# A transformer stack on one core: VectorE's small operands in a PSUM bank, fewer GpSimd steps, the mean square apart from the projection, new orders

### What does this kernel compute?

```python
x = x + attn_a(layernorm(x))   # x: (4, 2048, 256), float32
x = x + ffn(layernorm(x))
x = x + attn_b(layernorm(x))
x = x + ffn(layernorm(x))

# attn_a: 16 heads, a linear recurrence along the 2048 tokens
S = lam * S + k v_t;  o_t = q S            # per head
o = o * rsqrt(mean(o*o) + 1e-6) * norm_weight;  return o @ o_w.T

# attn_b: x_in = layer_norm(x, ln_w, ln_b); 16 heads of 64, softmax over the 4 sequences of a token
scores = einsum('ibnd,jbnd->ijbn', q, k) / 16
return x + einsum('ijbn,jbnd->ibnd', softmax(scores, axis=1), v) @ w_out.T

# ffn: base product plus one of four low-rank experts
proj = l2norm(x @ Wp.T + bp);  lw = softmax(proj @ l2norm(sim) * exp(temp))
ret = where(arange(4) == argmax(lw), lw, 0)     # the first maximum alone
return x @ W.T + sum_e ret[e] * (x @ Wd[e].T) @ Wu[e].T
```

### What does the change do?

- The bank `small` now holds only small operands of VectorE: the softmax maximum and inverse sum, the router's maximum, and mean and variance of two of the four layer norms. The router's product goes to bank 1 of `tp`, the sums of squares to bank 0.
- VectorE makes the router's comparisons itself, beside the maximum; GpSimd keeps three products of the choice. The double layer norm in front of attention b takes three GpSimd steps where it took nine. ScalarE's scaling of the squares in two layer norms goes to GpSimd.
- The sums of squares are a function of their own, later than the projection.
- The order within a slot is new on all four engines, and so is the map of projection groups to PSUM banks. Some functions move across the slot's border, among them the router's product and gate of the first feed-forward layer.

```diff
-        SM = [sb(f"SM{h}", [P, S, HH]) for h in range(2)]
-        SI = [sb(f"SI{h}", [P, S, HH]) for h in range(2)]
...
-        rest_ps = small[:, 0:S * REST].rearrange("p (s r) -> p s r", s=S)
-        ssq_ps = small[:, 340:340 + S]
+        rest_ps = tp[:, 1, 0:S * REST].rearrange("p (s r) -> p s r", s=S)
+        ssq_ps = tp[:, 0, 0:S]
+        SM = [small[:, 344 + 32 * h:376 + 32 * h].rearrange("p (i g) -> p i g", i=S) for h in range(2)]
+        SI = [small[:, 408 + 32 * h:440 + 32 * h].rearrange("p (i g) -> p i g", i=S) for h in range(2)]
+        router_max = [small[:, 472 + S * k:472 + S * (k + 1)] for k in range(2)]
+        MV = {k: small[:, 480 + S * k:480 + S * (k + 2)].rearrange("p (s a) -> p s a", s=S) for k in (0, 2)}
...
-        QKV_BANK = (0, 1, 2, 2, 1, 2, 1, 2, 0, 1, 0, 1, 0, 2, 0, 1, 1, 0, 0, 2)
+        QKV_BANK = (2, 1, 0, 0, 0, 2, 1, 0, 1, 2, 1, 0, 1, 0, 2, 1, 2, 0, 2, 1)
...
+            def sum_squares():
+
+                for s in range(S):
+                    mm = pe.matmul(ssq_ps[:, s:s + 1], YSQ[:, 0, s * P:(s + 1) * P], ones[:, 0:1],
+                                   start=True, stop=True)
+                mm.then_inc(squares_totalled, 1)
+
             def project():
 
-                for s in range(S):
-                    pe.matmul(ssq_ps[:, s:s + 1], YSQ[:, 0, s * P:(s + 1) * P], ones[:, 0:1],
-                              start=True, stop=True)
                 for s in range(S):
...
@@ TensorE, slot @@
+                if on[2]:
+                    wait(xT_ready[0], 2)
+                    rest(0)
+                if on[1]:
+                    wait(qkv_kept[4], 1)
+                    qkv_group(par, 7)
+                if on[0]:
+                    wait(pv_added[1], 0, 1)
+                    wait(rest_kept[0], 2)
+                    ends(tp1_users, 1)
+                    o_transposes(1, 1)
...
+                    wait(hg_ready[0], 2)
+                    wait(oT_kept[1], 0, 2)
+                    gate_T(0)
+                if on[1]:
+                    wait(qkv_kept[7], 1)
+                    qkv_group(par, 11)
                 if on[2]:
                     wait(hgT_kept[0], 2)
                     up(0)
...
+                if on[3]:
+                    wait(squares_summed, 3)
+                    wait(xT_ready[1], 0)
+                    ends(tp0_users, 6)
+                    sum_squares()
+                if on[0]:
+                    wait(xT_ready[1], 0)
+                    rest(1)
...
+                if on[1]:
+                    wait(rest_kept[1], 0)
+                    o_transposes(0, 1)
...
+                if on[1]:
                     wait(ms_ready, 3)
+                    o_transposes(0, 2)
...
@@ ScalarE @@
-            def variance(wait, at, src, k):
+            def variance(src, k):
 
                 for s in range(S):
-                    a = act.activation(junk_rows[:, s, :], src[:, s, :], ACT.Square, bias=NM[k][:, s:s + 1],
-                                       accum_out=MV[k][:, s, 1:2])
-                a.then_inc(ln_squares[k], 1)
-                wait(ln_squares[k], at)
-                act.activation(VE[k][:, :], MV[k][:, :, 1], ACT.Identity, scale=1.0 / D, bias=eps[:, 0:1]
-                               ).then_inc(ln_var[k], 1)
+                    a = act.activation(junk_rows[:, s, :], src[:, s, :], ACT.Square,
+                                       bias=NM[k][:, s:s + 1], accum_out=MS1[k][:, s, 1:2])
+                a.then_inc(ln_var[k], 1)
...
-                    wait(s_ready[0], 1)
-                    softmax_exp(0)
...
                 if on[2]:
                     wait(hgT_done[0], 2)
                     keep_gT(0)
                     if t == -1:
                         high_weights()
...
+                if on[1]:
+                    wait(s_ready[0], 1)
+                    softmax_exp(0)
...
@@ GpSimd @@
             def row_scale(k):
+                if k > 0:
+                    link(pool.tensor_scalar(VE[k][:, :], MS1[k][:, :, 1], 1.0 / D, LN_EPS, ALU.mult, ALU.add))
...
-                d, cu, ne = g["d"], g["cu"], g["ne"]
-                pool.tensor_scalar(g["eq"][:, :, :], d[:, :, :], 0.0, None, ALU.is_ge)
-                pool.tensor_scalar(ne[:, :, :], d[:, :, 1:3], 0.0, None, ALU.is_lt)
-                link(pool.tensor_scalar(cu[:, :, 1:2], d[:, :, 0:1], 0.0, None, ALU.is_lt))
-                link(pool.tensor_tensor(cu[:, :, 2:3], cu[:, :, 1:2], ne[:, :, 0:1], ALU.mult))
-                link(pool.tensor_tensor(cu[:, :, 3:4], cu[:, :, 2:3], ne[:, :, 1:2], ALU.mult))
+                cu = g["cu"]
+                link(pool.tensor_tensor(cu[:, :, 2:3], cu[:, :, 1:2], cu[:, :, 2:3], ALU.mult))
+                link(pool.tensor_tensor(cu[:, :, 3:4], cu[:, :, 2:3], cu[:, :, 3:4], ALU.mult))
...
             def attn_b_scales():
 
-                link(pool.tensor_tensor(RS[2][:, :], VE[2][:, :], m_half[:, :], ALU.pow))
-                link(pool.tensor_tensor(NR_[2][:, :], NM[2][:, :], RS[2][:, :], ALU.mult))
-                link(pool.tensor_scalar(R1P[:, :], RS[2][:, :], 1.0, None, ALU.add))
-                link(pool.tensor_tensor(B1[:, :], MV[2][:, :, 1], RS[2][:, :], ALU.mult))
-                link(pool.tensor_tensor(B2[:, :], B1[:, :], RS[2][:, :], ALU.mult))
-                link(pool.tensor_scalar(B3[:, :], B2[:, :], LN_EPS, None, ALU.add))
-                link(pool.tensor_tensor(B1[:, :], B3[:, :], m_half[:, :], ALU.pow))
-                link(pool.tensor_tensor(R12[:, :], RS[2][:, :], B1[:, :], ALU.mult))
-                pool.tensor_tensor(NR12[:, :], NM[2][:, :], R12[:, :], ALU.mult).then_inc(ln_scale[2], 1)
+                link(pool.tensor_tensor(RS2[:, :, :], VE2[:, :, :],
+                                        m_half[:, None, :].broadcast_to([P, 2, S]), ALU.pow))
+                pool.tensor_scalar(R1P[:, :], RS2[:, 0, :], 1.0, None, ALU.add)
+                pool.tensor_tensor(NR2[:, :, :], NM[2][:, None, :].broadcast_to([P, 2, S]), RS2[:, :, :],
+                                   ALU.mult).then_inc(ln_scale[2], 1)
...
@@ VectorE @@
-                mark(dve.tensor_scalar(NM[k][:, :], MV[k][:, :, 0], -1.0, None, ALU.mult))
-                dve.tensor_scalar(VE[k][:, :], MV[k][:, :, 1], LN_EPS, None, ALU.add
-                                  ).then_inc(ln_var[k], 1)
+                dve.tensor_scalar(NM[k][:, :], MV[k][:, :, 0], -1.0, None, ALU.mult)
+                if k == 0:
+                    dve.tensor_scalar(VE[0][:, :], MV[0][:, :, 1], LN_EPS, None, ALU.add).then_inc(ln_var[0], 1)
+                else:
+
+                    dve.tensor_scalar(VE2[:, 0, :], MV[2][:, :, 1], LN_EPS, None, ALU.add)
+                    dve.tensor_scalar(VE2[:, 1, :], MV[2][:, :, 1], 1.0 + LN_EPS, LN_EPS * LN_EPS,
+                                      ALU.mult, ALU.add).then_inc(ln_var[2], 1)
...
             def maximum(k):
-                link(dve.tensor_reduce(G[k]["m"][:, :], G[k]["lg"][:, :, :], AX.X, ALU.max))
-                dve.tensor_tensor(G[k]["d"][:, :, :], G[k]["lg"][:, :, :],
-                                  G[k]["m"][:, :, None].broadcast_to([P, S, NE]), ALU.subtract
-                                  ).then_inc(d_ready[k], 1)
+                link(dve.tensor_reduce(router_max[k], G[k]["lg"][:, :, :], AX.X, ALU.max))
+                top = router_max[k][:, :, None]
+                dve.tensor_tensor(G[k]["eq"][:, :, :], G[k]["lg"][:, :, :], top.broadcast_to([P, S, NE]), ALU.is_ge)
+                dve.tensor_tensor(G[k]["cu"][:, :, 1:NE], G[k]["lg"][:, :, 0:NE - 1],
+                                  top.broadcast_to([P, S, NE - 1]), ALU.is_lt)
+                dve.tensor_tensor(G[k]["d"][:, :, :], G[k]["lg"][:, :, :], top.broadcast_to([P, S, NE]),
+                                  ALU.subtract).then_inc(d_ready[k], 1)
```

More of the change, by code:

```diff
@@ L480, in slot @@
                 on = stages(t)
+                if on[2]:
+                    wait(xT_ready[0], 2)
+                    rest(0)
                 if on[1]:
-                    wait(qkv_kept[12], 1)
-                    qkv_group(par, 14)
+                    wait(qkv_kept[4], 1)
[6 more added lines that the diff above has]
+                if on[1]:
+                    wait(qkv_kept[6], 1)
+                    qkv_group(par, 8)
+                    value_of_key_0()
+                if on[0]:
+                    wait(pv_added[1], 0, 2)
+                    ends(tp0_users, 0)
+                    o_transposes(1, 2)
+                if on[1]:
+                    qkv_group(par, 9)
+                if on[2]:
+                    wait(res_ready, 1)
+                    base(0)
+                    wait(hg_ready[0], 2)
[4 more added lines that the diff above has]
+                    qkv_group(par, 11)
                 if on[2]:
@@ L496, in slot @@
                     wait(ffn_added[0], 2)
-                    ends(acc_users, 0)
+                    ends(acc_users, 2)
                     out_project(0)
                 if on[1]:
```

(220 more changed lines are left out.)

168 lines of the change are left out of this document (47 added, 121 removed).

### What did one profiled run look like?

One profiled execution on the slowest core, in us unless ns is written; L12 is line 12 of the kernel. 1 busy time (PEld: TensorE's weight loads), 2 busy tenths in 40 slices (PEclk: granted clock), 3 DMA queues, 4 the chain that ended last, 5 costly groups with the idle time before them and its releaser, 6 DMA issues.

```text
span 1178.6 us, 18938 instructions
## 1 busy us (share of the span) xinstructions
PE 1068.9 (91%) x6762; PEld 779.0 (66%) x6762; DVE 948.8 (81%) x1553; ACT 578.9 (49%) x1449; POOL 908.7 (77%) x1131
## 2 busy tenths in 40 slices
PE   2549799999999999999999999999999999999974
PEld 2435467776776767776776767776776767766663
DVE  3247899898989899898979898898979798797721
ACT  1335354636364654636364654636373755544312
POOL 1244878889788878889788878789787978788662
PEclk9769899999999999999999999999999999999986
DMA  6000000100000000100000000100000000000000
GB/s 244 1 0 19 1 18 2 36 1 19 19 18 18 18 18 0 36 0 18 18 18 18 18 18 0 36 0 18 18 18 19 18 19 2 18 1 20 1 18 18
DMA packets 20024, 23.51 MB, mean 20 GB/s; under 512 B 1693, under 2 KB 18698, under 8 KB 19850
## 3 DMA queue, kind: packets, MB, share of 16 engines
q1 hardware_dynamic: 19978, 22.91, 5.9%
HBM read 14.52 MB, written 8.39 MB: 19 GB/s over the span
## 4 chain that ended last, share of the span: by engine, by line
DVE 37%; PE 31%; POOL 12%; issue 12%; ACT 7%; DMA 0%; SPq 0%; DVEq 0%; POOLq 0%; ACTq 0%
PE qkv_ps L393 9%; DVE QK L1294 7%; PE acc L459 6%; DVE SC L1301 6%; DVE OT_LO L1278 4%; PE acc L413 4%; POOL PV L949 4%; DVE Y L1225 4%; DVE BS L1203 3%; PE small L421 3%; PE tp L402 3%; DVE SD L1310 3%; POOL XL L987 2%; DVE NM L1208 2%; PE tp L451 2%
## 5 line engine op out<-in xcount | busy, mean ns | idle before, releaser
L949 POOL TENSOR_TENSOR PV<-V,PR 128x1536 f32<-128x1536 f32 x128 | 352.7, 2761 | 11.8 <-DVE PR L1318 11.8
L1294 DVE TENSOR_TENSOR QK<-K,qkv_ps 128x1536 f32<-128x1536 f32 x128 | 222.4, 1748 | 4.6 <-PE qkv_ps L393 1.8
L1301 DVE TENSOR_REDUCE SC<-QK 128x24 f32<-128x1536 f32 x128 | 221.5, 1741 | 0.7
L710 ACT ACTIVATE OT_HI<-tp 128x512 f16<-128x512 f32 x128 | 75.1, 587 | 232.2 <-PE tp L451 232.2
L957 POOL TENSOR_TENSOR PV<-PV 128x512 f32<-128x512 f32 x128 | 162.8, 1273 | 5.0
L393 PE MATMUL qkv_ps<-W_HI,DHI 128*128 128x512 f16 x384 | 146.2, 381 | 1.1 <-DVE QK L1294 0.8
L393 PE MATMUL qkv_ps<-W_HI,DLO 128*128 128x512 f16 x384 | 146.1, 381 | 0.0
L393 PE MATMUL qkv_ps<-W_LO,DHI 128*128 128x512 f16 x384 | 146.1, 380 | 0.0
L459 PE MATMUL acc<-W_OUT_HI,OT_HI 128*128 128x256 f16 x512 | 140.4, 274 | 2.5 <-DVE OT_LO L1278 2.4
L451 PE MATMUL tp<-identity,PV 128*128 128x128 f32 x1024 | 135.3, 276 | 7.5 <-DVE carry L1229 3.5
L459 PE MATMUL acc<-W_OUT_LO,OT_HI 128*128 128x256 f16 x512 | 140.2, 274 | 0.0
(11 more groups left out here) (152 smaller groups left out, 2256.6 us busy)
## 6 DMA issues: line engine op xcount, KB each, us to landing
X<-in_x SPq DMA_DIRECT2D x16, 512.0 KB, 3.9
out_x<-X SPq DMA_DIRECT2D x16, 512.0 KB, 2.9
PV<-in_w_qkvT SPq DMA_DIRECT2D x3, 1024.0 KB, 10.7
FFN<-in_w_v SPq DMA_DIRECT2D x1, 1024.0 KB, 4.8
V<-in_w_outT SPq DMA_DIRECT2D x1, 768.0 KB, 6.6
W_FFN<-in_w_ffnT SPq DMA_DIRECT2D x1, 335.0 KB, 3.5
WO_A<-in_o_wT SPq DMA_DIRECT2D x1, 256.0 KB, 2.8
V<-in_w_outT SPq DMA_DIRECT2D x1, 256.0 KB, 6.7
```

What stands on the lines that cost most here:

```text
L710: act.activation(OT_HI[:, S * h:S * h + S, i * P:(i + 1) * P], tp[:, (S * h + i) % 2, :].rearrange("p (q n) -> p q n", q=NF // 2), ACT.Cop ...
L949: pool.tensor_tensor(PV[:, i, :, :].rearrange("p j (g d) -> p j g d", g=HH), V[h][:, :, :].rearrange("p j (g d) -> p j g d", g=HH), PR[h][ ...
L1294: dve.tensor_tensor(QK[i % 2][:, :, :], K[h][:, :, :], qkv_ps[QKV_BANK[g]][:, None, :].broadcast_to([P, NKEY, FH]), ALU.mult).then_inc(qkv ...
L1301: summed[i % 2] = mark(dve.tensor_reduce(SC[h][:, i, 1:4, :], QK[i % 2][:, :, :].rearrange("p j (g d) -> p j g d", g=HH), AX.X, ALU.add))
```

### What were the times without the change?

| | |
|---|---|
| median of 3 runs | 1182.16 us (1182.02 to 1182.46) |
| the profiled execution | 1180.43 us, span 1178.6 us |
| TensorE matmul busy | 1068.9 us (91%) |
| VectorE busy | 948.8 us (81%) |
| GpSimd busy | 908.7 us (77%) |
| ScalarE busy | 578.9 us (49%) |
| the chain that ended last | VectorE 37%, TensorE 31%, GpSimd 12%, issue 12%, ScalarE 7% |

### What was expected?

The prediction took TensorE to bound the steady state; 19 us from its waits over 16 blocks plus 3 us from filling and draining gave 1182 - 22 = 1160 us, range 1142 to 1180 us.

### Faster or slower?

Run time went up by 0.80%.

The changed kernel takes 1192.04 us (median of 4 runs, 1189.45 to 1192.95) against 1182.17 us before: ratio 1.0080, 95% interval 1.0062 to 1.0097. It is slower by 9.9 us. The profiled execution took 1191.84 us, with a span of 1190.0 us against 1178.6 us.

The account below looks back on a forecast made before the run.

Parts of the forecast that it names:

- 19 us over 16 blocks: Steady-state slots: 1.2 us of TensorE's waits per slot expected to go, which over 16 blocks is 19 us.
- TensorE bounds the steady state and only its waits can be had: Steady state: TensorE busy 64.85 of 66.60 us; VectorE (59.60) and GpSimd (56.41) matter only through waits they cause.
- the 1.75 us taken from a stretch of 66.60 us: TensorE in about one slot: at most some 1.75 us per slot can be had, as it is busy 64.85 us.
- the two small VectorE instructions: Negated mean (2148 ns), softmax maximum's subtraction (1584 ns): PSUM operands give VectorE about 2 x 2.0 and 2 x 1.2 us per slot.
- 1.2 us of TensorE's waits per slot would go: TensorE, each slot: 0.8 us for the gate, plus part of the waits for the scan and the low halves.
- The wait for the gate's copy: TensorE idles 6.4 us in eight slots for ScalarE's copy of the gate's transpose; 0.8 us per slot expected to go.
- The way named to a slower result: TensorE waits for VectorE's readers in the transposes' two banks: three 1 us waits per slot, 1211 us; slower 0.14.
- the filling and draining slots would give 3 us more: Slots that fill and drain the pipeline, where VectorE is nearer the path: may give 3 us more.

### Why was the prediction wrong?

The forecast was 1160 us; the changed kernel took 1192.04 us, the kernel before 1182.17 us. The main cause of the slowdown is one new wait on TensorE in every plain slot (one without the instruction fetch told below), made by the new order and the new map of projection groups to PSUM banks, which no run separates. At the start of a slot TensorE makes the router's product; VectorE keeps that first (0.50 us), then sums (1.74 us) and multiplies (1.75 us), and only the last frees the PSUM bank that TensorE's projection group 8 needs. TensorE has too little to do in between and idles 1.88 us. Moving three pieces of TensorE's work (the product for the first key's value, a set of transposes and group 9) ahead of group 8, with all else as changed, gave 1159.7 us, where the changed kernel took 1192.04 us and the kernel before 1181 to 1182 us. The twelve slots in the middle of the run fell from 804.1 to 779.2 us; 6.2 us of these 24.9 us are instruction fetches that this run did not have either, so that about 18.7 us, or 1.6 us per slot, are the wait. The rest of the gain lies in the slots that fill and drain the pipeline. The fetches are a second, smaller cause: in a run without them and with the wait, the twelve slots still took 797.9 us, against 792.1 us before the change.

That 1159.7 us equals the forecast is in part luck. Against the kernel before, the twelve slots gave 12.9 us, 1.1 us each, where the forecast had 19 us over 16 blocks, and filling and draining gave 9.2 us, where it had 3 us.

Point by point:

- **That TensorE bounds the steady state and only its waits can be had** was right. VectorE lost 67 us of busy time and GpSimd 42 us over the kernel, and the time rose with TensorE's waits. What could be had was a little less than the 1.75 us taken from a stretch of 66.60 us: slots took 65.9 to 66.2 us, and the old waits came to 12.3 us in eight slots, 1.5 us each.
- **That the two small VectorE instructions (the negated mean and the subtraction of the softmax maximum) run long beside GpSimd's products and stop doing so with an operand in PSUM** was right: 2148 to 162 ns and 1584 to 288 ns. With the operands put back in SBUF, all else as changed, they took 695 and 948 ns, a plain slot 67.06 instead of 66.52 us, and the kernel 1203.85 us. The Trainium skill, on the page "SBUF — State Buffer", section "Who interferes with whom", says that VectorE and GpSimd share one port pair as an exclusive lock: a copy or a tensor_scalar in a two-port mode contends for it, whoever issues first holds it for the whole instruction, and a VectorE instruction with two SBUF inputs contends with a GpSimd instruction that reads SBUF. The trace agrees: the instructions with a PSUM operand became short, and the copy of the scan's last column, which stayed in SBUF, rose to 2726 ns and ended at the border of two GpSimd products, as these rows of the timeline after show (516.63 and half of 5.48 is 519.37, 516.72 and 2.69 is 519.41).

```profile
516.63 5.48 POOL L955 TENSOR_TENSOR PV<-V,PR 128x1536 f32<-128x1536 f32 x2
...
516.72 2.69 DVE L1237 COPY carry<-Y 128x8 f32<-128x8 f32 x1
```

- **That 1.2 us of TensorE's waits per slot would go** was right for the old waits: 12.3 us in eight slots fell to 1.9 us, 1.3 us per slot. The wait for the gate's copy, 6.4 us, went wholly.
- **That they would go without replacement** is the step that failed: "Of TensorE's 1.75 us I expect 1.2 us to go" was put into the sum as if the new order had no waits of its own. It had one of 1.88 us per plain slot. The forecast did price new waits as a way to a slower time, but in another place (next point). A plain slot rose from about 66.0 to 66.52 us instead of falling to 64.8 us.
- **The way named to a slower result**, new waits for readers of the router's product and the sums of squares in the transposes' banks, is not what happened. In the timeline after, the transposes that wait for the kept router product start without a gap (427.42 us, right behind the projection group that began at 426.13 us). The wait that came hangs on the same VectorE instruction, but through VectorE's order and a projection bank.
- **Not foreseen at all**: in two of the slots TensorE waited about 2 us for its own instructions after the branch back to the loop's start, and ran at the 1.2 GHz level for a while after the idle time; these slots took 69.5 and 70.0 us. The branch back itself took 4.43 and 4.90 us there, and 0.25 us or less in the other passes. With 188 instructions put ahead of the loop both were plain again and twelve slots took 6.2 us less, though the whole kernel took 1201.28 us because of the 14.4 us that the added instructions cost at the start. With 8 instructions the long slots stayed (1194.13 us). So without the fetches the kernel would be some 6 us faster and still slower than before, and the rule behind them stays open.
- **That the filling and draining slots would give 3 us more** did not hold: filling took 5.9 us less, but draining 5.3 us more, together 0.6 us. Work moved across the slot's border would do both; that was not tried alone.

The sum that does fit, by parts of the span: -5.9 us of filling, +4.7 us in ten plain slots, +7.2 us in the two long ones and +5.3 us of draining make +11.3 us, against +11.4 us between the two profiled spans. In a plain slot, 1.3 us of old waits left and 1.88 us came.

### What carries over to other kernels?

When a change reorders several in-order engines, price the waits that the new order makes, not only those that it ends: for each buffer that two engines hand back and forth, add up what stands in front of the freeing instruction on its engine (here 0.50 + 1.74 + 1.75 us) and compare it with the work that the waiting engine has left (here one group and one set of transposes, about 2.2 us). Freeing 67 us on an engine that is not the bottleneck gave nothing as long as one bank was freed 1.9 us late; three pieces of work moved ahead of one group on TensorE turned +0.8% into -1.7%, some 0.5% of it by instruction fetches that went as well.

### What did the hardware show?

- A tiny SBUF-to-SBUF copy of VectorE (128x8) took 171 ns or 2726 ns by what GpSimd ran beside it. With fewer small steps on GpSimd, its next product began 0.09 us before the copy, where it had begun 1.26 us after it. With the small operands back in SBUF the copy came 0.76 us after the product's start and took 2028 ns; in both slow cases it ended with that product. No run changed GpSimd's steps alone. In the run with group 8 moved, that copy is TensorE's largest wait left (4.3 us in 300 to 832.8 us).
- TensorE's loop body was fetched again after two of the four branches back (45 packets of the instruction queue instead of 27, and 0.74 instead of 0.44 MB), with an idle time of 1.9 and 2.4 us and the granted clock at 0.83 over the 10 us around the first. The Trainium skill, on the page "Runtime: NRT & Kernel Launch", section "Instruction fetch mechanics", says that instructions come in blocks of 16 KiB and that a taken branch to a place outside the current two-page window forces a fetch before going on. The traces agree with the block size (0.74 MB in 45 packets is 16.4 KB each) and with the stall at those two branches. At the other two branches back, over the same body, TensorE did not stall; why some passes of the loop needed the fetch and others did not, no run here shows.
- Waits that are already met are not free on TensorE: 376 of them, in 188 instructions ahead of all work, followed one another at some 107 ns per instruction and put off the first scan by 14.4 us. Eight such instructions put it off by 0.2 us only, since TensorE's first matmul waits for VectorE until 6.63 us anyway.
